# Output-layer products behind the transposes and the value products in TensorE's order of the latent loop

## The chip, the core and the metric

The kernel runs on one core of one Trainium2 chip. The metric is the device time of one execution in microseconds (us). Before the change it is 3001.16 us, the median of three runs (2992.91, 3001.16 and 3001.7 us).

The core has five engines with a queue each, which work through their instructions in order and meet only at semaphores: TensorE (PE; its weight loads are a row of their own, PEld), VectorE (DVE), ScalarE (ACT), GpSimd (POOL), and SyncE (SP), which issues DMAs.

## The reference, cut to what matters

The program is a small language model tower: n-gram embeddings, a retention layer, a mixture of experts, an attention layer, and last a latent attention with a large output layer. The change lies in that last one, for 2 batches of 1024 tokens, 8 groups of 16 heads, and 100 latents:

```python
qk = einsum('bsghd,blgd->bghsl', q, kc) * 128 ** -0.5
att = softmax(qk, axis=-1)                                  # over 100 latents
z = einsum('bghsl,blgd->bsghd', att, vc).reshape(b, s, 16384)
zn = l2norm(z, 16384) * wz_g1
h1 = silu(zn @ wz_w1 + wz_b1)                               # 16384 -> 256
h1n = l2norm(h1, 256) * wz_g2
out = silu(h1n @ wz_w2 + wz_b2)
```

## The kernel before, in words

`latent` ends with a loop over 512 steps. A step `n` is one head of one half batch (512 tokens): `steps[n] = (q, c, j)`, with `q` one of 52 fives of heads (26 for each batch, the last of a batch with 3 heads), `c` the half and `j` the head in its five. A regular five takes ten steps, five for each half. I number them i = 0 to 9, so that j is i modulo 5; 49 of the fives are regular in this sense, and the rest of the steps (22) are the two short fives and the last full one, which is mixed with the last short one.

The weights are folded: for a head, `share` is its latent values times the output layer's weights (100 rows by 256), so that the hidden row `ps_h` is a sum over heads of `share` times the transposed attention. `z` is needed for its norm only.

What TensorE does in a step, each in a function of its own:

- `score(k)`, three products of 500 columns for one tile of 128 tokens and five heads. Scores run ahead by 4 to 8 steps and stand in steps i = 0, 1, 2, 3, 5, 6, 7, 8. They write `ps_s[k % 2]`.
- `make_wk` (step i = 9, ten products of 100 columns) and `make_share` (i = 3, 4 and 8, four, four and two products of 256 columns), which make the folded weights of the next five in the bank of `ps_s` that is free.
- `add(n)`, the six output-layer products of head n into `ps_h` (125 or 100 rows by 512 columns). Four of them read the high part of `attT[n % 2]` and wait for `attT_high`, the last two read the low part and wait for `attT_ready`. The fifth head of a full five has none (its rows are packed behind the other four), so there is no `add` in steps i = 4 and 9: 412 adds of six, 2472 products.
- `turn(n + 1)`, four transposes of the next head's attention into `ps_t`. There is one `ps_t`, so it waits until the low part of head n has been read out of it (`attT_ready` of n).
- `reduce_heads(n)`, three products for z of head n into `ps_z`. It waits for `attT_ready` of n and for the squares of head n - 1.

What the others do for it, in their own order in step n:

- ACT: the high parts of new weights (`high_wk`, `high_share`), `high(n + 1)` (L2111, copies `ps_t` to the high part of `attT`), the exponentials of the tile scored in this step (L2092), `square(n)` (L2118), `copy_last` (L2101).
- DVE: `shift(k)` of the tile scored in this step (L1905 the maxima, L1910 their subtraction, both out of `ps_s`), the low parts of new weights (`low_wk` L1938, `low_share` L1944), `total(k - 1)` (L1917, and the reciprocal L1919), then `low(n + 1)` (L1925, releases `attT_ready`), and in step i = 5 `mean_wq` (L1930 and L1932). In the stretch in which the first batch's result is worked out, further small instructions for a Newton root stand behind `low` in steps i = 4 and 9.
- POOL: `weight(k - 1)` (L1860, behind the reciprocal), `add_squares(n - 1)` (L1873), and the scaling of weights.

All of this is one fixed order, written out by the loops; there is no planner. TensorE's loop is the one that the change touches.

Of the kernel before, what the change touches and what calls it, by code (L numbers as in the profile page):

```python
# [1330 lines left out]
def latent(nc, io, keep):  # L1331
# [10 lines left out]
    with ExitStack() as ctx:  # L1342
# [337 lines left out]
        with ExitStack() as late:  # L1680
            m2 = Core(nc, late, "latm")
            K = B * NS
# [74 lines left out]
            def due(n, stage):  # L1757

                return [(i, b, c) for i, (b, c) in enumerate(units) if when(b, c, stage) == n]
# [12 lines left out]
            def spare_bank(n):  # L1772

                return ps_s[:, (last_scored(n) + (1 if scored(n) else 0)) % 2]

            def free_from(n):

                return n + 1 if scored(n) else n + 2
# [416 lines left out]
            def _(e):  # L2195
                def free_spare(n):

                    if n in wk_at:
                        e.wait_ge(s["wk_ready"], START + wk_at[n] + 1)
                    if n in share_at:  # L2200
                        q, i = share_at[n]
                        e.wait_ge(s["share_ready"], START + pieces_before(q) + i + 1)
                    if n < ENDING[0]["norm"]:
                        for i, b, c in due(n, "norm"):
                            e.wait_ge(s["norm_kept"], START + i + 1)
                        for i, b, c in due(n, "wide"):
                            e.wait_ge(s["h_scaled"], START + i + 1)
                        for i, b, c in due(n, "power"):
                            e.wait_ge(s["power_kept"], START + i + 1)
                        for i, b, c in due(n, "result"):  # L2210
                            e.wait_ge(s["pre_ready"], START + i + 1)

                def score(k):

                    q, c, i = tile_of(k)
                    tile, cols = q // NQ * TB + 4 * c + i, slice(0, heads_of(q) * L)
                    if i == 0:
                        e.wait_ge(s["wk_ready"], START + q + 1)
                    if k >= 2:
                        e.wait_ge(s["shifted"], START + k - 1)  # L2220
                    for i, (x_part, w_part) in enumerate(PARTS):
                        mm = e.matmul(ps_s[:, k % 2, cols], xr[:, x_part, tile * P:(tile + 1) * P], wk[:, q % 2, w_part, cols],  # L2222
                                      start=(i == 0), stop=(i == 2))
                    mm.then_inc(s["scores_ready"], 1)

                def make_wk(q, bank):
                    e.wait_ge(s["wq_ready"], START + q + 1)
                    for j in range(heads_of(q)):
                        mm = e.matmul(bank[:, j * L:(j + 1) * L], wq[:, j, :], kcT[:, group(q, j), :], start=True, stop=True)  # L2229
                    mm.then_inc(s["wk_made"], 1)  # L2230
# [23 lines left out]
                def add(n):  # L2254

                    (q, c, j), w = steps[n], width(n)
                    if full(q) and j == QH - 1:
                        return
                    if j == 0:
                        e.wait_ge(s["share_ready"], START + pieces_before(q + 1))  # L2260
                        if full(q):
                            e.wait_ge(rows_in[q % 2], 16 * (QH - 1) * sum(1 for i in range(q + 1) if full(i) and i % 2 == q % 2))
                    if n % NS in (0, QH) and n >= NS:
                        e.wait_ge(s["h_kept"], START + 2 * c + 2)
                    e.wait_ge(s["attT_high"], START + n + 1)
                    for a_part, w_parts in ((0, (0, 1)), (1, (0,))):
                        if a_part == 1:
                            e.wait_ge(s["attT_ready"], START + n + 1)
                        for f in range(2):
                            for w_part in w_parts:  # L2270
                                cols = slice(j * FF2 + f * P, j * FF2 + (f + 1) * P)
                                mm = e.matmul(ps_h[:, f, c, :], share[0:w, q % 2, w_part, cols], attT[0:w, n % 2, a_part],  # L2272
                                              start=(n % NS in (0, QH) and (a_part, w_part) == (0, 0)),
                                              stop=(n + 1 == half_done(q // NQ, c) and a_part == 1), skip_group_check=True)
                    mm.then_inc(s["added"], 1)

                def reduce_heads(n):

                    q, c, j = steps[n]
                    e.wait_ge(s["squared"], START + n)  # L2280
                    e.wait_ge(s["attT_ready"], START + n + 1)
                    for i, (v_part, a_part) in enumerate(PARTS):
                        mm = e.matmul(ps_z[:], vc[:, v_part, group(q, j)], attT[0:L, n % 2, a_part], start=(i == 0), stop=(i == 2))  # L2283
                    mm.then_inc(s["z_ready"], 1)
# [66 lines left out]
                for n in range(-LEAD, END):  # L2351
                    for made in (n - 2, n - 1):
                        if made >= -LEAD and free_from(made) == n:
                            free_spare(made)
                    for k in scored(n):
                        score(k)
                    if n in wk_at or n in share_at:
                        e.wait_ge(s["shifted"], START + last_scored(n) + (0 if scored(n) else 1))
                    if n in wk_at:
                        make_wk(wk_at[n], spare_bank(n))  # L2360
                    if n in share_at:
                        make_share(*share_at[n], spare_bank(n))
                    if n <= scored_at[KT - 1]:
                        if any(due(n, stage) for stage in ("norm", "wide", "power", "result")):
                            e.wait_ge(s["shifted"], START + last_scored(n) + (0 if scored(n) else 1))
                        tail(n)
                    if 0 <= n < K:
                        add(n)
                    if 0 <= n + 1 < K:
                        turn(n + 1)  # L2370
                    if 0 <= n < K:
                        reduce_heads(n)
                    if n > scored_at[KT - 1]:
                        e.wait_ge(s["shifted"], START + KT)
                        tail(n)
# [104 lines left out]
```

## Time and profile before

| | |
|---|---|
| median of three runs | 3001.16 us |
| span of the profiled execution | 3028.8 us |
| mean granted TensorE clock | 0.963 |
| PE busy | 2763.4 us, 91% |
| PEld, DVE, ACT, POOL busy | 2254.7, 2304.7, 1750.5, 2066.4 us |
| latent loop | about 1385 us to the end |

The profile is of one execution, whose span is 27.6 us above the median; no other time of that execution is shown. Matmuls are pipelined and their ends are modelled, so a PE that is busy all the time may still have waited inside a group of matmuls: the distance between the starts of two groups tells more than the busy time does.

### The profile page before, as it was taken

Reading aid. Unit: us, or ns where it says so; the run is one execution under the profiler, and the core shown is the slowest. Engines: PE = TensorE matmul, PEld = TensorE weight load, DVE = VectorE, ACT = ScalarE, POOL = GpSimd, SP = SyncE. Lnnn points to the kernel's source line nnn. Section 1 sums busy time; section 2 is a strip of 40 time slices with the busy share of each in tenths; the row PEclk is TensorE's granted clock in tenths of the full one; section 3 lists DMA queues with packets and bytes.
Section 4 is the critical chain, followed back from the end, with each engine's and each line's share of the span. In section 5 each row is a group of like instructions: output and inputs, shape, how many; then the busy total and the mean of one; then the engine's idle time right before and its main releaser. Section 6 shows DMA issues by size and latency. Waiting matters only on the chain.

```text
span 3028.8 us, 44705 instructions
## 1 busy us (share of the span) xinstructions
PE 2763.4 (91%) x14694; PEld 2254.7 (74%) x14726; DVE 2304.7 (76%) x4021; ACT 1750.5 (58%) x3390; POOL 2066.4 (68%) x1503
## 2 busy tenths in 40 slices
PE   1698887888999999689999999999999999999998
PEld 1366665776888888568888888888777787788886
DVE  1599888436666666578888888888888888888885
ACT  0498877335666666346665655665555555566553
POOL 7199876105777777347777777777777777677773
PEclk7799999798999999899999999999999999999998
DMA  2011000000000000100111101111010101111100
GB/s 83 15 24 27 22 22 8 29 29 1 1 1 1 1 1 1 64 32 33 35 46 35 45 32 35 46 35 43 33 34 32 46 32 35 39 45 35 38 27 8
DMA packets 44691, 87.00 MB, mean 29 GB/s; under 512 B 10676, under 2 KB 24780, under 8 KB 43824
## 3 DMA queue, kind: packets, MB, share of 16 engines
q1 hardware_dynamic: 42928, 81.00, 8.3%
q0 software_dynamic: 1536, 3.15, 0.4%
q8 instruction: 121, 1.98, 0.3%
q14 instruction: 106, 0.87, 0.1%
HBM read 64.44 MB, written 1.05 MB: 22 GB/s over the span
## 4 chain that ended last, share of the span: by engine, by line
PE 47%; DVE 5%; issue 3%; POOL 1%; ACT 1%; POOLq 0%; ACTq 0%; DVEq 0%
PE lat_ps_h L2272 17%; PE lat_ps_z L2283 10%; PE lat_ps_s L2222 8%; PE lat_ps_t L2251 7%; PE lat_ps_s L2238 3%; PE lat_ps_s L2229 2%; POOL lat_zz L1873 1%; DVE latm_attT L1925 1%; DVE latm_sc L1910 1%; DVE latm_top L1905 1%; DVE latm_tot L1917 1%; DVE lat_wq_sum L1930 0%; DVE lat_share L1944 0%; ACT lat_zsq L2118 0%; ACT lat_share L2132 0%
## 5 line engine op out<-in xcount | busy, mean ns | idle before, releaser
L1860 POOL TENSOR_TENSOR latm_att<-latm_sc,latm_tot 128x500 f32<-128x500 f32 (+1 forms) x416 | 421.5, 1013 | 433.1 <-DVE latm_tot L1919 422.3
L2272 PE MATMUL lat_ps_h<-latm_attT,lat_share 125*128 125x512 f32 (+1 forms) x2472 | 682.8, 408 | 22.3 <-DVE latm_attT L1925 19.0
L1873 POOL TENSOR_TENSOR lat_zz<-lat_zz,lat_zsq 128x512 f32<-128x512 f32 x507 | 657.0, 1296 | 20.4 <-ACT lat_zsq L2118 13.0
L2111 ACT CAST latm_attT<-lat_ps_t 125x512 fp32r<-125x512 f32 (+1 forms) x512 | 301.8, 589 | 618.4 <-PE lat_ps_t L2251 618.4
L2272 PEld LDWEIGHTS lat_ps_h<-latm_attT,lat_share 125*128 125x128 f32 (+1 forms) x2472 | 460.2, 189 | 150.4 <-DVE latm_attT L1925 45.6
L2283 PE MATMUL lat_ps_z<-latm_attT,lat_vc 100*128 100x512 f32 x1536 | 483.9, 423 | 0.2 <-ACT lat_zsq L2118 0.2
L1067 POOL TENSOR_SCALAR mha_probs<-mha_probs,mha_inv 128x1024 f32<-128x1024 f32 x128 | 364.7, 2850 | 112.3 <-DVE mha_inv L1288 112.3
L1925 DVE TENSOR_TENSOR latm_attT<-lat_ps_t,latm_attT 125x512 fp32r<-125x512 f32 (+1 forms) x512 | 347.9, 680 | 102.9 <-ACT latm_attT L2111 102.5
L2222 PE MATMUL lat_ps_s<-lat_wk,lat_xr 128*128 128x500 f32 (+1 forms) x1248 | 350.3, 389 | 11.7 <-PEq L97 4.8
L371 POOL TENSOR_TENSOR ret_probs<-ret_probs,ret_shared 128x1024 f32<-128x1024 f32 x128 | 306.5, 2428 | 46.7 <-ACT ret_probs L587 46.7
L2251 PEld LDWEIGHTS lat_ps_t<-ident,latm_att 128*125 128x125 f32 (+1 forms) x2048 | 283.4, 174 | 64.1 <-POOL latm_att L1860 16.7
L2251 PE MATMUL lat_ps_t<-ident,latm_att 128*125 128x128 f32 (+1 forms) x2048 | 313.9, 275 | 1.8 <-DVE latm_attT L1925 1.7
L2118 ACT ACTIVATE lat_zsq<-lat_ps_z 128x512 f32<-128x512 f32 x512 | 302.6, 591 | 14.3 <-PE lat_ps_z L2283 4.7
L1910 DVE TENSOR_TENSOR latm_sc<-lat_ps_s,latm_top 128x500 f32<-128x500 f32 (+1 forms) x416 | 278.8, 670 | 14.3
L1905 DVE TENSOR_REDUCE latm_top<-lat_ps_s 128x5 f32<-128x500 f32 (+1 forms) x416 | 277.1, 666 | 15.6 <-PE lat_ps_s L2222 3.9
L2222 PEld LDWEIGHTS lat_ps_s<-lat_wk,lat_xr 128*128 128x128 f32 x1248 | 235.1, 190 | 68.2 <-issue 6.8
L2092 ACT ACTIVATE latm_sc<-latm_sc 128x500 f32<-128x500 f32 (+1 forms) x416 | 256.6, 618 | 48.5 <-DVE latm_sc L1910 48.5
L1917 DVE TENSOR_REDUCE latm_tot<-latm_sc 128x5 f32<-128x500 f32 (+1 forms) x416 | 272.8, 656 | 1.5 <-ACT latm_sc L2092 1.5
L2283 PEld LDWEIGHTS lat_ps_z<-latm_attT,lat_vc 100*128 100x128 f32 x1536 | 251.2, 190 | 22.6 <-ACT lat_zsq L2118 0.4
L1295 DVE TENSOR_TENSOR mha_probsT<-mha_psT,mha_probsT 128x512 fp32r<-128x512 f32 x256 | 164.6, 684 | 95.7 <-ACT mha_probsT L1222 95.7
L1222 ACT CAST mha_probsT<-mha_psT 128x512 fp32r<-128x512 f32 x256 | 138.0, 590 | 155.3 <-PE mha_psT L1135 154.2
L1119 PE MATMUL mha_psS<-mha_keys,mha_xr 128*128 128x512 f32 x768 | 209.1, 407 | 1.2 <-ACT mha_probs L1213 1.2
(375 smaller groups left out, 4783.4 us busy)
## 6 DMA issues: line engine op xcount, KB each, us to landing
lat_w_in<-in_w_fives SPq DMA_DIRECT2D x52, 640.0 KB, 4.2
lat_wq_in<-in_wq_fives SPq DMA_DIRECT2D x52, 320.0 KB, 2.9
lat_share<-lat_share SPq DMA_DIRECT2D x200, 50.0 KB
ret_qk_head<-ret_qk_parts SPq DMA_DIRECT2D x256, 32.0 KB, 2.0
moe_w<-in_W SPq DMA_DIRECT2D x2, 1024.0 KB, 5.4
ret_xpos<-in_xpos_q SPq DMA_DIRECT2D x1, 1024.0 KB
ret_xpos<-in_xpos_k SPq DMA_DIRECT2D x1, 1024.0 KB
latw_wkv<-in_Wkv SPq DMA_DIRECT2D x1, 1024.0 KB
```

Source lines behind the costliest of these rows:

```text
L371: nc.gpsimd.tensor_tensor(probs[:, k % 4].rearrange("p (j s) -> p j s", j=TB), probs[:, k % 4].rearrange("p (j s) -> p j s", j=TB), decay[ ...
L1067: nc.gpsimd.tensor_scalar(probs[:, step % 4], probs[:, step % 4], inv[:, step % TB:step % TB + 1], None, ALU.mult).then_inc(s["normed"], 1)
L1860: nc.gpsimd.tensor_tensor(att[:, k % SLOTS].rearrange("p (j l) -> p j l", j=QH)[:, 0:n, 0:L], sc[:, u, 0:n * L].rearrange("p (j l) -> p j ...
L1873: nc.gpsimd.tensor_tensor(dst, dst, zsq[:, n % 2], ALU.add).then_inc(s["zz_added"], 1)
L1905: e.tensor_reduce(top[:, k % 2, 0:n], src, AX.X, ALU.max).then_inc(s["topped"], 1)
L1910: e.tensor_tensor(sc[:, k % 3, 0:n * L].rearrange("p (j l) -> p j l", j=n), src, top[:, k % 2, 0:n].unsqueeze(2).to_broadcast([P, n, L]), ...
L1917: e.tensor_reduce(tot[:, u, 0:n], sc[:, u, 0:n * L].rearrange("p (j l) -> p j l", j=n), AX.X, ALU.add).then_inc(s["summed"], 1)
L1925: e.tensor_tensor(attT[0:w, n % 2, 1], ps_t[0:w, :], attT[0:w, n % 2, 0].bitcast(F32), ALU.subtract).then_inc(s["attT_ready"], 1)
L2222: mm = e.matmul(ps_s[:, k % 2, cols], xr[:, x_part, tile * P:(tile + 1) * P], wk[:, q % 2, w_part, cols], start=(i == 0), stop=(i == 2))
L2251: mm = e.transpose(ps_t[0:w, i * P:(i + 1) * P], att[:, (k + i) % SLOTS, j * ROWS:j * ROWS + w], ident[:])
L2272: mm = e.matmul(ps_h[:, f, c, :], share[0:w, q % 2, w_part, cols], attT[0:w, n % 2, a_part], start=(n % NS in (0, QH) and (a_part, w_part) ...
L2283: mm = e.matmul(ps_z[:], vc[:, v_part, group(q, j)], attT[0:L, n % 2, a_part], start=(i == 0), stop=(i == 2))
```

## The change

In TensorE's loop `add(n)` moves from in front of `turn(n + 1)` to behind `reduce_heads(n)`. No instruction is added or taken away, and no other engine's order changes.

```diff
@@ TensorE's loop in latent @@
                         tail(n)
-                    if 0 <= n < K:
-                        add(n)
                     if 0 <= n + 1 < K:
                         turn(n + 1)
                     if 0 <= n < K:
                         reduce_heads(n)
+                        add(n)
                     if n > scored_at[KT - 1]:
```

## Rows read from the trace of the kernel before

**Rows 1.** Busy time by stretch: us; PE, PEld, DVE, ACT, POOL; clock; DMA.

```profile
1385.00:2080.00 695.00, 695.00 (x3550) 571.52 (x3551) 589.86 (x1051) 417.62 (x876) 535.36 (x468) 1.00 0.11 39
...
2190.00:2660.00 470.00, 450.43 (x2304) 366.16 (x2304) 403.19 (x722) 269.17 (x558) 340.63 (x295) 1.00 0.11 37
...
2935.00:3028.80 93.80, 79.39 (x424) 65.69 (x422) 54.05 (x147) 36.57 (x71) 39.60 (x37) 0.89 0.02 6
```

**Rows 2.** Line L1925 (`low`), from 1385 us to 2960 us: idle before, waiters (us, times).

```profile
  ACT latm_attT L2111: 87.3, 265
...
  PEld lat_ps_h L2272: 44.5, 60
  PE lat_ps_h L2272: 19.0, 23
```

**Rows 3.** Timeline of PE from 1802 us: start, length, line, operation.

```profile
1802.79 1.25 PE L2229 MATMUL lat_ps_s<-lat_kcT,lat_wq 128*128 128x100 f32 x10
...
1808.27 0.85 PE L2222 MATMUL lat_ps_s<-lat_wk,lat_xr 128*128 128x500 f32 x3
1808.96 1.56 PE L2272 MATMUL lat_ps_h<-latm_attT,lat_share 125*128 125x512 f32 x6
1810.36 0.60 PE L2251 MATMUL lat_ps_t<-ident,latm_att 128*125 128x128 f32 x4
1810.71 0.94 PE L2283 MATMUL lat_ps_z<-latm_attT,lat_vc 100*128 100x512 f32 x3
1811.49 0.85 PE L2222 MATMUL lat_ps_s<-lat_wk,lat_xr 128*128 128x500 f32 x3
...
1818.79 1.03 PE L2238 MATMUL lat_ps_s<-lat_w_in,lat_vcg 128*100 128x256 f32 x4
1819.74 0.67 PE L2251 MATMUL lat_ps_t<-ident,latm_att 128*125 128x128 f32 x4
...
1828.07 1.81 PE L2272 MATMUL lat_ps_h<-latm_attT,lat_share 125*128 125x512 f32 x6
```

**Rows 4.** Timeline of DVE in the same stretch.

```profile
1804.69 0.68 DVE L1938 TENSOR_TENSOR lat_wk<-lat_ps_s,lat_wk 128x500 fp32r<-128x500 f32 x1 [1.09 <-ACT lat_wk L2125]
1805.29 0.68 DVE L1925 TENSOR_TENSOR latm_attT<-lat_ps_t,latm_attT 125x512 fp32r<-125x512 f32 x1
...
1818.91 0.69 DVE L1925 TENSOR_TENSOR latm_attT<-lat_ps_t,latm_attT 100x512 fp32r<-100x512 f32 x1 [0.33 <-ACT latm_attT L2111]
...
1823.87 0.19 DVE L1919 RECIPROCAL latm_tot<-latm_tot 128x5 f32<-128x5 f32 x1
...
1825.74 0.69 DVE L1932 SCALAR_TENSOR_TENSOR lat_wq_sum<-lat_wq_sum,lat_bq 128x5 f32<-128x5 f32 x1
1826.35 0.67 DVE L1905 TENSOR_REDUCE latm_top<-lat_ps_s 128x5 f32<-128x500 f32 x1
...
1828.34 0.19 DVE L1919 RECIPROCAL latm_tot<-latm_tot 128x5 f32<-128x5 f32 x1
1828.45 0.65 DVE L1925 TENSOR_TENSOR latm_attT<-lat_ps_t,latm_attT 125x512 fp32r<-125x512 f32 x1
```

**Rows 5.** Timeline of PEld: the weight load that waits in `add` at i = 7.

```profile
1829.15 0.30 PEld L2272 LDWEIGHTS lat_ps_h<-latm_attT,lat_share 125*128 125x128 f32 x2 [0.42 <-DVE latm_attT L1925]
```

**Rows 6.** Timeline of ACT in the same stretch.

```profile
1804.08 0.58 ACT L2125 CAST lat_wk<-lat_ps_s 128x500 fp32r<-128x500 f32 x1
...
1811.00 0.59 ACT L2111 CAST latm_attT<-lat_ps_t 125x512 fp32r<-125x512 f32 x1 [1.36 <-PE lat_ps_t L2251]
```

**Rows 7.** Timeline of POOL beside `mean_wq`.

```profile
1825.12 1.29 POOL L1873 TENSOR_TENSOR lat_zz<-lat_zz,lat_zsq 128x512 f32<-128x512 f32 x1
```

**Rows 8.** Line L1932 over the whole trace: length in ns, min/median/max.

```profile
L1932 DVE SCALAR_TENSOR_TENSOR lat_wq_sum<-lat_wq_sum,lat_bq x51: 165/684/1044, 1319.8 to 2926.6; 128x5 f32<-128x5 f32 x51
```

**Rows 9.** Timeline of PE where the first batch's root is worked out.

```profile
2202.35 0.74 PE L2272 MATMUL lat_ps_h<-latm_attT,lat_share 125*128 125x512 f32 x2 [0.83 <-DVE latm_attT L1925]
```

## The prediction

> **What bounds the kernel now.** I read the busy times by stretch first, for the latent loop alone. In the 695 us from 1385 us TensorE is busy for all of them and DVE for 590 (85%); where the first batch's result is worked out, from 2190 us, TensorE has 450 of 470 us and DVE 403 (86%); in the last 94 us TensorE has 79 [rows 1]. So TensorE sets the pace, with DVE close behind. Next the waits on `low`, the one result that every moved piece needs: in the loop the weight loads of `add` waited for it 60 times, 44.5 us in all, and 19.0 us of that shows as idle PE; `low` itself sat 87.3 us waiting for ACT's copy [rows 2]. These 44.5 us are most of what any reordering of TensorE could give back. Last the timelines. The reader is to see that in a regular step the groups start at fixed distances, with no gap [rows 3]: scores to add 0.69, add to turn 1.40, turn to reduce 0.35, reduce to scores 0.78, together 3.22 us, though the modelled lengths overlap by 0.16 us a group (1.56 against 1.40). That is TensorE's own pace. A wait hides in the length: the six products of `add` at i = 7 took 1.81 instead of 1.56 [rows 3], because the last two weight loads sat 0.42 us until `low` was done [rows 5]. So a regular five of ten steps already loses 0.25 us there.
>
> **What the change does to the deadlines.** Nothing is added or removed: 2472 add products, 2048 transposes and 1536 value products stay, with the same 3.22 us a step when nothing waits. No DMA moves: SP's queue waits for weights made and scaled, and those keep their place. What moves is when TensorE needs `low(n)`, and when DVE gets what `low(n)` stands behind.
>
> Cover from transpose to need. Before, between `turn(n)` and the first instruction that needs `low(n)` (the fifth product of `add(n)`) lie three value products, three scores and four adds: ten. Behind the change it is `turn(n + 1)`, and there lie three value products, six adds and three scores: twelve, 0.47 us more (two times 1.40 / 6). By this count alone the change helps.
>
> But `low(n)` doesn't hang on its transposes alone. In DVE's queue it stands behind `shift` and `total` of the tile scored one step earlier. From the start of a group of scores to the need of the `low` behind them it was 3.22 + 0.69 + 0.93 (four adds) = 4.84 us, and becomes 3.22 + 0.69 = 3.91 us. So `low` is due 0.93 us earlier, counted from the scores, in all steps whose need was in an `add`. Queued behind the waiting `turn` are then `reduce_heads`, `add` and the next scores, the last of which DVE waits for.
>
> **A regular step after.** Scores start at 0 and are there at 0.85; the next engine starts 0.04 us later (the transposes of 1810.36, 0.60 long, released ACT at 1811.00 [rows 3, 6]). DVE starts its maxima at 0.89, and `low` 2.10 us behind them, 0.65 long (1826.35 to 1828.45 [rows 4]): done at 3.64. To a transpose waiting for it I add 0.14 us (`low` ended at 1819.60, the transposes began at 1819.74 [rows 3, 4]): 3.78, against 3.91 wanted. No stall, with 0.13 us left; before the margin was about 1 us. The range of that return is 0.05 us (end of `low` at 1829.10, weight load at 1829.15 [rows 4, 5]) to perhaps 0.3.
>
> **The three places in a five where DVE is later than that.**
>
> 1. Weights at i = 4 (`make_share`, no scores, no add). From its start: done 1.03, ACT + 0.04 (1802.79 + 1.25 = 1804.04 to 1804.08), DVE's low part 0.61 later (1804.69), `low` 0.60 behind it (1805.29), 0.68 long, return 0.14 [rows 3, 4, 6]: 3.10 us. TensorE now wants it at 0.87 (the group, 1.03 less 0.16) + 0.35 + 0.78 + 0.69 = 2.69. Stall 0.41. Before there were 0.93 us more: none.
> 2. Weights at i = 9 (`make_wk`): 1.25 + 0.04 + 0.61 + 0.60 + 0.68 + 0.14 = 3.32, wanted at 1.09 + 0.35 + 0.78 + 0.69 = 2.91. Stall 0.41.
> 3. `mean_wq` at i = 5. Counted from the scores of that step, which come before the stall of place 1: `turn` 1.10, `reduce` 1.45, `add` 2.23, scores 3.63, `turn` 4.32, scores 6.85, `turn` wanted at 7.54. DVE: maxima 0.89, reciprocal 1.99 later (1826.35 to 1828.34), the next maxima 2.48 behind that reciprocal, with `low` and `mean_wq` between (1823.87 to 1826.35), so 5.36; `low` 2.10 + 0.65 on, 8.11; return, 8.25 [rows 4]. Stall 0.71. Before it was the 0.25 us.
>
> The 2.48 us of place 3 hold a tiny instruction of 5 columns that took 0.69 us and ended at 1826.43, when POOL's 1.29 us instruction of 1825.12 ended at 1826.41 [rows 4, 7]; over the trace it took 0.165 to 1.044 us [rows 8]. In the changed kernel POOL starts behind the same reciprocal, so I take the same 2.48; were the small instruction free, place 3 would cost 0.5 less, were it at its longest, 0.35 more. The Trainium skill, "SBUF — State Buffer", Who interferes with whom, says that VectorE and GpSimd share one pair of ports under an exclusive lock held for a whole instruction, the loser blocked. By that rule the small instruction ends with POOL's, and the trace agrees (0.02 us between the two ends); it speaks against this change, since a VectorE that no longer runs ahead pays such a block in full. By the rule place 3 is 0.71, without it 0.71 less 0.52 (0.69 less the shortest, 0.17).
>
> **Taken back.** The 0.25 us at i = 7, and 0.08 at i = 4: 0.95 between the two groups there instead of 0.87 [rows 3]. A five: 0.41 + 0.41 + 0.71 - 0.25 - 0.08 = +1.20 us.
>
> **Where the first batch's result is worked out** (some 15 fives), Newton instructions make DVE later still: PE sat idle for 0.83 us in the middle of one `add` [rows 9]. The lateness stays; only the slack in front of it shrinks, as in the other fives. I take the same 1.20, bounds 0.9 and 1.5. The 22 irregular steps I take at zero, give or take 3 us: their scores are shorter, their waits mixed.
>
> **The end.** From 2935 us PE is idle 14.4 us [rows 1]; there latency rules, and a `turn` that no longer stands behind the last two adds (0.47 us) is earlier. Some six such steps: -3 us, bounds 0 and -6.
>
> **The sum.** 49 x 1.20 = 58.8, less 3: +56 us. It is a difference of two schedules built from one execution with a span of 3028.8 us, 27.6 above the median; I put it on the median: 3001 + 56 = 3057 us.
>
> [...]
>
> **Rivals.**
>
> - *Faster.* What holds `low` is ACT's copy, not DVE's queue: it waited for ACT 265 times [rows 2], also at 1818.91 (0.33 us) [rows 4]. Then the cover of twelve decides, the waits in `add` go, and the gain is between 19 and 44.5 us: 2969. It decides if `shift` and `total` are done before the copy is, that is, if DVE gets its scores over 0.9 us before the transposes start, as it does now; against it, they now start only 0.69 us before. Chance 0.07.
> - *No change.* DVE's margin takes the 0.93 us up: 3001. It needs a margin in the three places that the timeline doesn't show. Chance 0.06.
> - *A smaller loss.* One of the three places goes free (the small instruction meets no POOL, or ACT's copies come sooner): +0.3 to +0.8 a five, 3013 to 3037. Chance 0.17.
> - *DVE becomes the bound.* The return is 0.3 us instead of 0.14. Then the regular step has no margin either; a stall puts the next scores off as well, so half of the 0.03 us lack shows in the regular steps, and the three places cost 0.16 more each, with the small instruction at its longest 0.35 more: 1.20 + 0.1 + 0.48 + 0.35 = 2.1 a five, +100 us, 3101. Chance 0.10, half of it below 3092, where only some of this comes.
>
> The forecast has 0.60 and a range of its own, +0.9 to +1.6 a five: 3042 to 3076. The range for 8 in 10 leaves out faster and no change below (0.13) and the worst of DVE above (0.05): 3012 to 3092. About 0.3% (9 us) is what a measurement of this kernel tells from no change: faster 0.07, same 0.07, slower 0.86.
>
> **What the changed profile would show.** PE idle before transposes (L2251), released by `low` (L1925), about three times a five, some 0.4, 0.7 and 0.4 us, where now `add` waits; no waits of `add` on `low`; a five longer by 1.2 us; DVE waiting for scores in front of its maxima (L1905) in regular steps, where it waits for ACT in front of `low` now. If transposes don't wait, the deadline argument is wrong; if they wait and the time is the same, the waits were there before, hidden in groups; if they wait in regular steps too, the return was mis-sized.

## The result, and the profile after

The changed kernel takes 3056.01 us (median of four runs, 3044.93 to 3056.24); the kernel before, run beside it, 2997.03 us. The ratio is 1.0192, with a 95% interval from 1.0170 to 1.0215: 59 us slower, where the prediction said 3057 us.

The rows of after that answer to those of before come from an execution of 3044.93 us, the fastest of the four and 11 us below the median. The profiled execution of before is slow ahead of the latent loop, whose first `make_wk` starts at 1325.5 us there and at 1284.6 us here, so whole spans can't be compared and I go by stretches of the loop. First the page: the busy time, and the chain that ended last; below them the same chain in the kernel before.

```profile
PE 2777.3 (91%) x14694; PEld 2250.9 (74%) x14726; DVE 2290.0 (75%) x4021; ACT 1796.4 (59%) x3390; POOL 2065.3 (68%) x1503
...
PE 37%; DVE 16%; issue 3%; ACT 2%; POOL 1%; POOLq 0%; DVEq 0%; ACTq 0%
```

```profile
PE 47%; DVE 5%; issue 3%; POOL 1%; ACT 1%; POOLq 0%; ACTq 0%; DVEq 0%
```

PE's busy time rose by only 14 us, and its share of the span is 91% in both. The chain is what moved: before, it ran 47% over PE and 5% over DVE. DVE has nothing more to do (2290 us against 2305), but 16% of the span now hangs on it.

The busy times by stretch (columns as in [rows 1]):

```profile
1385.00:2080.00 695.00, 679.15 (x3433) 550.07 (x3433) 562.44 (x1015) 424.86 (x847) 514.55 (x451) 1.00 0.11 38
2190.00:2660.00 470.00, 439.39 (x2209) 352.58 (x2208) 384.09 (x695) 269.33 (x537) 326.91 (x284) 0.99 0.11 35
```

In the same 695 us TensorE gets through 3433 instructions instead of 3550 [rows 1], 3.3% fewer, and has 16 us of idle time that it did not have. The granted clock is 1.00 in both, so it is not the clock. In the second stretch, where the first batch's root is worked out, it is 0.99 against 1.00: at 2404 and at 2650 us the clock dips to the lower of its two levels, 1.2 GHz (0.50 from 2404.5 to 2407 us), and in the kernel before it does not dip there. Who waits for `low` (us, times), from 1385 us to 2960 us:

```profile
  ACT latm_attT L2111: 2.4, 5
...
  PEld lat_ps_t L2251: 121.3, 153
  PE lat_ps_t L2251: 50.8, 104
```

Against [rows 2] all three have turned over. `low` no longer waits for ACT (2.4 us instead of 87.3); `add` no longer waits for `low` at all; in its place the transposes do, 153 times in the some 46 fives of the window, a little over three a five. DVE, for its part, now waits for TensorE's scores; these are the waits of the changed kernel from 1385 us to 2980 us (the last number is the longest):

```profile
DVE latm_top L1905 <- PE lat_ps_s L2222: 129.0, 187, 1.5
...
PEld lat_ps_t L2251 <- DVE latm_attT L1925: 123.4, 155, 2.5
```

The waits themselves, in one regular five, on PE's timeline:

```profile
1844.15 1.25 PE L2229 MATMUL lat_ps_s<-lat_kcT,lat_wq 128*128 128x100 f32 x10
...
1846.40 0.86 PE L2222 MATMUL lat_ps_s<-lat_wk,lat_xr 128*128 128x500 f32 x3
1847.39 0.70 PE L2251 MATMUL lat_ps_t<-ident,latm_att 128*125 128x128 f32 x4
1847.84 0.94 PE L2283 MATMUL lat_ps_z<-latm_attT,lat_vc 100*128 100x512 f32 x3
...
1853.23 0.85 PE L2222 MATMUL lat_ps_s<-lat_wk,lat_xr 128*128 128x500 f32 x3
1853.92 0.60 PE L2251 MATMUL lat_ps_t<-ident,latm_att 128*125 128x128 f32 x4
...
1860.52 1.03 PE L2238 MATMUL lat_ps_s<-lat_w_in,lat_vcg 128*100 128x256 f32 x4
...
1862.52 0.85 PE L2222 MATMUL lat_ps_s<-lat_wk,lat_xr 128*128 128x500 f32 x3
1863.54 0.70 PE L2251 MATMUL lat_ps_t<-ident,latm_att 128*125 128x128 f32 x4 [0.18 <-DVE latm_attT L1925]
1864.00 0.95 PE L2283 MATMUL lat_ps_z<-latm_attT,lat_vc 100*128 100x512 f32 x3
...
1869.38 0.85 PE L2222 MATMUL lat_ps_s<-lat_wk,lat_xr 128*128 128x500 f32 x3
1870.69 0.70 PE L2251 MATMUL lat_ps_t<-ident,latm_att 128*125 128x128 f32 x4 [0.46 <-DVE latm_attT L1925]
1871.15 0.94 PE L2283 MATMUL lat_ps_z<-latm_attT,lat_vc 100*128 100x512 f32 x3
```

Read the distances, not the bracketed idle time. From scores to transposes it is 0.69 in a regular step (1853.23 to 1853.92); at place 2 it is 0.99, at place 1 1.02, at place 3 1.31. The stalls are 0.30 (place 2), 0.33 (place 1) and 0.62 us (place 3), and the brackets show none, 0.18 and 0.46 of them: the modelled length of the scores covers some 0.16 of each, and the 0.13 us left at place 2 has no bracket. A second cost stands behind each: transposes that waited take 0.70 instead of 0.60 us, and the next group starts 0.45 or 0.46 instead of 0.36 us later. The next `make_wk` starts at 1877.00: a five of 32.85 us. The same distance before is 31.73 us. Over the regular fives outside the stretch of the root the distance is 32.81 to 32.85 us, against 31.72 to 31.76.

DVE and POOL around place 3:

```profile
1865.41 0.19 DVE L1919 RECIPROCAL latm_tot<-latm_tot 128x5 f32<-128x5 f32 x1
...
1866.66 1.28 POOL L1873 TENSOR_TENSOR lat_zz<-lat_zz,lat_zsq 128x512 f32<-128x512 f32 x1
1866.93 1.04 DVE L1932 SCALAR_TENSOR_TENSOR lat_wq_sum<-lat_wq_sum,lat_bq 128x5 f32<-128x5 f32 x1
...
1867.89 0.67 DVE L1905 TENSOR_REDUCE latm_top<-lat_ps_s 128x5 f32<-128x500 f32 x1
...
1869.99 0.65 DVE L1925 TENSOR_TENSOR latm_attT<-lat_ps_t,latm_attT 125x512 fp32r<-125x512 f32 x1
```

The 5-column instruction lasts 1.04 us and ends at 1867.97, POOL's at 1867.94. `low` follows 2.10 us behind the maxima of 1867.89, ends at 1870.64, and the transposes start at 1870.69.

### The profile page after: what moved, and what is told of

Read it like the earlier page. It is cut to its first block, busy times and chain, and to the rows that moved or that the text cites. A ratio compares the mean times of both kernels' runs of the same rounds, so it can differ in the third digit from the quotient of the medians.

```text
span 3043.0 us, 44706 instructions
## 1 busy us (share of the span) xinstructions
PE 2777.3 (91%) x14694; PEld 2250.9 (74%) x14726; DVE 2290.0 (75%) x4021; ACT 1796.4 (59%) x3390; POOL 2065.3 (68%) x1503
## 3 DMA queue, kind: packets, MB, share of 16 engines
HBM read 64.44 MB, written 1.05 MB: 22 GB/s over the span
## 4 chain that ended last, share of the span: by engine, by line
PE 37%; DVE 16%; issue 3%; ACT 2%; POOL 1%; POOLq 0%; DVEq 0%; ACTq 0%
PE lat_ps_h L2272 14%; PE lat_ps_z L2283 7%; PE lat_ps_t L2251 5%; PE lat_ps_s L2222 5%; DVE latm_attT L1925 4%; PE lat_ps_s L2238 4%; DVE latm_sc L1910 2%; DVE latm_top L1905 2%; DVE latm_tot L1917 2%; PE lat_ps_s L2229 2%; DVE lat_share L1944 1%; DVE lat_wq_sum L1930 1%; DVE lat_wk L1938 1%; ACT lat_share L2132 1%; ACT lat_wk L2125 1%
## 5 line engine op out<-in xcount | busy, mean ns | idle before, releaser
L2272 PE MATMUL lat_ps_h<-latm_attT,lat_share 125*128 125x512 f32 (+1 forms) x2472 | 646.6, 397 | 0.0
L2272 PEld LDWEIGHTS lat_ps_h<-latm_attT,lat_share 125*128 125x128 f32 (+1 forms) x2472 | 467.4, 189 | 111.2
L2251 PEld LDWEIGHTS lat_ps_t<-ident,latm_att 128*125 128x125 f32 (+1 forms) x2048 | 273.0, 175 | 164.6 <-DVE latm_attT L1925 130.1
L2251 PE MATMUL lat_ps_t<-ident,latm_att 128*125 128x128 f32 (+1 forms) x2048 | 326.8, 282 | 65.1 <-DVE latm_attT L1925 58.7
L1925 DVE TENSOR_TENSOR latm_attT<-lat_ps_t,latm_attT 125x512 fp32r<-125x512 f32 (+1 forms) x512 | 336.7, 658 | 8.6 <-ACT latm_attT L2111 8.2
```

The lines of the kernel that those rows point to most:

```text
L1925: e.tensor_tensor(attT[0:w, n % 2, 1], ps_t[0:w, :], attT[0:w, n % 2, 0].bitcast(F32), ALU.subtract).then_inc(s["attT_ready"], 1)
L2251: mm = e.transpose(ps_t[0:w, i * P:(i + 1) * P], att[:, (k + i) % SLOTS, j * ROWS:j * ROWS + w], ident[:])
```

## The experiments

All times are medians; the kernel before took 2999.75 to 2999.95 us beside them. "Five" is the distance between the starts of two `make_wk` groups in regular fives; it is 31.74 us before and 32.83 us after.

### Which piece of TensorE's order carries the loss

**Only the transposes ahead of `add`** (label e11, against the changed kernel):

```diff
                     if 0 <= n + 1 < K:
                         turn(n + 1)
                     if 0 <= n < K:
-                        reduce_heads(n)
                         add(n)
+                        reduce_heads(n)
```

> One part of the change alone: the transposes in front of add, the value products behind it. Theory: the transposes of head n + 1 are due 0.93 us earlier as in the changed kernel, and that alone makes the loss: 3050 to 3062 us. Rival (the value products in front of add make some of it): 3015 to 3040.

Measured 3053.17 us, ratio 1.0188 [1.0164, 1.0213], a five of 32.80 us: the loss of the whole change. Its transposes wait as often: between 1400 and 2050 us their weight loads waited 60 times for `low`, 41.0 us in all, in the changed kernel 60 times and 40.5 us, and they stall at the same three places (0.98, 1.03 and 1.30 us from scores to transposes). Moving the value products adds nothing to it.

**Only the value products ahead of `add`** (e12): in front of the transposes there stand first `reduce_heads(n)`, then `add(n)`.

```diff
-                    if 0 <= n + 1 < K:
-                        turn(n + 1)
                     if 0 <= n < K:
                         reduce_heads(n)
                         add(n)
+                    if 0 <= n + 1 < K:
+                        turn(n + 1)
```

> The other part alone: the value products in front of add, the transposes behind it. Between the transposes of a head and the value products that need its low part lie three scores alone, so here ACT's copy and low decide, in every step: 0.60 + 0.04 + 0.62 + 0.68 + 0.06 = 2.00 us from the start of the transposes, against 0.36 + 0.68 = 1.04 wanted; with the slower start behind a wait 1.06 lost in 8 steps of a five, 0.9 and 0.7 in the two others, 9.6 in all, 0.5 of it for waits that were there before: 3440 to 3480 us. If VectorE's queue were the only thing that low hangs on, nothing of that would be lost: under 3060.

Measured 3467.53 us, ratio 1.1583 [1.1553, 1.1613], a five of 41.6 us. The timeline of one step, all engines:

```profile
1799.72 0.59 ACT L2111 CAST latm_attT<-lat_ps_t 125x512 fp32r<-125x512 f32 x1 [2.62 <-PE lat_ps_t L2251]
...
1800.72 0.59 ACT L2118 ACTIVATE lat_zsq<-lat_ps_z 128x512 f32<-128x512 f32 x1
...
1801.36 0.96 PE L2283 MATMUL lat_ps_z<-latm_attT,lat_vc 100*128 100x512 f32 x3 [0.99 <-ACT lat_zsq L2118]
...
1803.56 0.60 PE L2251 MATMUL lat_ps_t<-ident,latm_att 128*125 128x128 f32 x4
...
1804.19 0.59 ACT L2111 CAST latm_attT<-lat_ps_t 125x512 fp32r<-125x512 f32 x1 [2.62 <-PE lat_ps_t L2251]
```

It is a closed ring: ACT's copy waits for the transposes, the squares stand behind the copy and the exponentials in ACT's queue, the value products wait for the squares, `add` and the transposes for the value products. Once round takes 4.47 us (1799.72 to 1804.19). Eight such steps and the two without exponentials and `add`, of 2.9 us each (the value products of 1810.34 and 1813.23), are 41.6 us. The time is the one expected, but not by the cause expected. That was `low`, with 2.00 us from transposes to value products; here it is 2.28 (1799.08 to 1801.36), and the squares end last: between 1400 and 2050 us value products waited 110 times for them and 31 times for `low`. So the two halves of the change are not two gains to be added: the value products may go ahead only where the transposes do.

### The three places

**The old order at the three places, the new one elsewhere** (e1). `place(n)` is i; at i = 0, 5 and 7 `add` stands in front again.

```diff
+                    if 0 <= n < K and place(n) in (0, 5, 7):
+                        add(n)
                     if 0 <= n + 1 < K:
                         turn(n + 1)
                     if 0 <= n < K:
                         reduce_heads(n)
+                    if 0 <= n < K and not place(n) in (0, 5, 7):
                         add(n)
```

> The changed kernel with add back in front of the transposes in steps i = 0, 5 and 7 of a regular five, the new order in all other steps. Theory (low is due 0.93 us earlier counted from the scores, and only three places of a five are later than that): the stalls of about 0.34, 0.31 and 0.63 us are gone, and the 0.25 us wait of before at i = 7 shrinks to 0.1: 2980 to 2992 us, a little below the 2997 of before. Rival (the new order costs TensorE a little in every step, from another succession of groups): five of eight adds still stand in it, so five eighths of 59 us remain: about 3034.

Measured 3009.94 us (11 runs), ratio 1.0030 [1.0017, 1.0042], a five of 31.8 to 31.9 us. This gives back 46 of the 56 us (3056 less 3000 us), but it missed the 2980 to 2992 us expected, and not by chance. PE, ACT and DVE from 1731 us (the added lines shift the numbers by 3: L2254 are the transposes, L2114 ACT's copy, L1928 `low`):

```profile
1731.88 0.59 ACT L2114 CAST latm_attT<-lat_ps_t 125x512 fp32r<-125x512 f32 x1 [1.89 <-PE lat_ps_t L2254]
...
1732.38 0.84 PE L2225 MATMUL lat_ps_s<-lat_wk,lat_xr 128*128 128x500 f32 x3
1732.50 0.69 DVE L1928 TENSOR_TENSOR latm_attT<-lat_ps_t,latm_attT 125x512 fp32r<-125x512 f32 x1 [0.25 <-ACT latm_attT L2114]
...
1733.24 0.70 PE L2254 MATMUL lat_ps_t<-ident,latm_att 128*125 128x128 f32 x4
```

Where an old step is followed by a new one, its transposes come late and the next ones early: between them lie three value products and three scores, six products instead of twelve. There `low` waits for ACT's copy, 0.25 us, not for DVE's queue. Scores to transposes is 0.86 instead of 0.68, and the transposes are slow again, 0.10. Twice a five (it is the same at 1748.32) that is 0.56 us, and 31.28, the sum of a five's distances without any wait, plus 0.56 is the 31.84 measured. The first rival named this mechanism; it exists where the cover is short. Against the kernel before that makes 3 us over the 34 regular fives outside the root's stretch; the 12 long fives in that stretch are 8.5 us longer together. Four of them hold a short dip of the granted clock to 0.50 (at 2175, 2315, 2386 and 2625 us), which the kernel before doesn't have there. What a dip costs can be read off two fives that are equal in the kernel before, one with and one without it: 36.79 and 35.60 us here (before 35.58 and 35.57), 37.86 and 36.66 in e5 (before 36.27 and 36.26), so 1.2 us. Four of them would be some 5 of the 8.5 us, by estimate.

**The new order at the three places alone** (e2), the same edit with `not in` for `in`.

> The complement: the new order in steps i = 0, 5 and 7 alone, the old one elsewhere. Theory: each of the three places is 3.91 us from the scores in front of it, as in the changed kernel, so all three stalls stay: 3048 to 3056 us. Rival (an even cost in every add that is moved): three eighths of 59 us: about 3019.

Measured 3069.34 us, ratio 1.0239 [1.0220, 1.0259], a five of 33.04 us: worse than the whole change, and above the 3048 to 3056 us expected. So the three places alone make a loss of the full size and more. Their stalls are those of the changed kernel: from scores to transposes 0.98, 1.04 and 1.30 us, where it has 0.98, 1.03 and 1.29 (in fives from 1713 and 1721 us). The 0.2 us more a five come from i = 4, where the old order keeps its own wait: from `make_share` to the value products it is 0.96 + 0.43 us as in the kernel before, and 0.86 + 0.36 in the changed one. That is 7 of the 13 us more; 5 us lie in the stretch of the root, where five fives hold a dip of the clock instead of two.

### What makes place 3

**POOL's instruction beside `mean_wq` made short** (e5). Of the squares of one head in ten, that of i = 4, only 8 of 512 columns are added, so the norm in the output lacks the rest.

```diff
-                        nc.gpsimd.tensor_tensor(dst, dst, zsq[:, n % 2], ALU.add).then_inc(s["zz_added"], 1)
+                        few = 8 if place(n) == 4 else BANK
+                        nc.gpsimd.tensor_tensor(dst[:, 0:few], dst[:, 0:few], zsq[:, n % 2, 0:few], ALU.add).then_inc(s["zz_added"], 1)
```

> The changed kernel, in which GpSimd adds only 8 of 512 columns of the squares of head i = 4 (the rest of that head's squares is left out of the norm), so that nothing long runs on GpSimd beside the small instruction of mean_wq. Theory with the shared port: that instruction takes 0.17 instead of about 1.0 us, the next maxima start some 0.8 us earlier, place 3 goes: 3022 to 3030 us. Rival (the small instruction is slow for another reason, GpSimd doesn't matter): 3056.

Measured 3018.99 us, ratio 1.0068 [1.0047, 1.0088], a five of 32.11 to 32.17 us; 3 us below what was expected. The small instruction over the whole trace (min/median/max in ns), first in this kernel (L1936), then in the changed one:

```profile
L1936 DVE SCALAR_TENSOR_TENSOR lat_wq_sum<-lat_wq_sum,lat_bq x51: 164/165/1047, 1291.5 to 2919.8; 128x5 f32<-128x5 f32 x51
```

```profile
L1932 DVE SCALAR_TENSOR_TENSOR lat_wq_sum<-lat_wq_sum,lat_bq x51: 166/1037/1060, 1278.9 to 2940.9; 128x5 f32<-128x5 f32 x51
```

Its median falls from 1.037 to 0.165 us with nothing changed on DVE. The stall of place 3 goes as a whole, 0.62 + 0.10 us; 32.83 less 0.72 is 32.11. Places 1 and 2 stay (0.35 and 0.30 us). One instruction of POOL, met at the wrong time, was 37 of the 56 us.

**`mean_wq` one step earlier, in the changed kernel** (e4): in step i = 4, ahead of the new weights; POOL's first scaling of the weights, whose result it reads, goes one step ahead too.

```diff
-            wq_at = {(begins[q - 1] - (9 if q == FIVES - 1 else 7) if q > 1 else 1 - LEAD): q for q in range(1, FIVES)}
+            wq_at = {(begins[q - 1] - (9 if q == FIVES - 1 else 8) if q > 1 else 1 - LEAD): q for q in range(1, FIVES)}
...
                         shift(k)
+                    if n - 2 in wq_at:
+                        mean_wq(wq_at[n - 2])
...
                         low(n + 1)
-                    if n - 2 in wq_at:
-                        mean_wq(wq_at[n - 2])
```

> The changed kernel with mean_wq one step earlier, at the head of step i = 4 (and the scaling in front of it at i = 2), where VectorE sat 1.3 us waiting for ACT's copy of the new weights. Theory: place 3 goes (0.73 us with the slower transposes behind the wait), while the low part of the new weights at i = 4 comes up to 0.4 us later and place 1 grows by as much: 3026 to 3042 us. Rival (VectorE's total work is what counts, wherever mean_wq stands): 3056.

Measured 3026.16 us, ratio 1.0094 [1.0072, 1.0117], a five of 32.5 us. Place 3 is gone, but place 1 grew; PE there:

```profile
1838.22 0.84 PE L2222 MATMUL lat_ps_s<-lat_wk,lat_xr 128*128 128x500 f32 x3
1839.62 0.70 PE L2251 MATMUL lat_ps_t<-ident,latm_att 128*125 128x128 f32 x4 [0.56 <-DVE latm_attT L1925]
```

The small instruction still meets POOL (1.03 us at 1837.34), and ends in front of the low part of the new weights: 1.40 us from scores to transposes where it was 1.02.

**The same move in the kernel before** (e6).

> The kernel before with the same move of mean_wq. Theory: the wait of add at i = 7 (0.25 us a five) goes, and low at i = 4 has 0.9 us to spare: 12 us less, 2983 to 2992 us. Rival: VectorE's work is the same, and the wait only moves to i = 5: 2997 to 3000.

Measured 2973.45 us, ratio 0.9917 [0.9899, 0.9934], better than expected and faster than both kernels. Its five is 31.50 us: the 0.25 us at i = 7 are won, as there `low` is no longer late. From 31.74 that makes 8 us over the 34 regular fives outside the root's stretch; in that stretch the 12 long fives are 20 us shorter together. Who waits for `low` from 2150 us to 2699 us, in the kernel before and in this one:

```profile
  PEld lat_ps_h L2272: 31.4, 29
  PE lat_ps_h L2272: 18.7, 22
```

```profile
  PEld lat_ps_h L2272: 7.6, 11
  PE lat_ps_h L2272: 3.1, 8
```

24 us of waits in the weight loads are gone there, where DVE is latest. That a rare instruction out of the way is worth more in that stretch than in the others was not expected.

### Making `low` earlier

**`low` ahead of `total` on DVE, in the changed kernel** (e3):

```diff
-                    for k in finished(n)[-1:]:
-                        total(k)
                     if 0 <= n + 1 < K:
                         low(n + 1)
+                    for k in finished(n)[-1:]:
+                        total(k)
```

> The changed kernel with low in front of total and its reciprocal in VectorE's queue. Theory (what low stands behind in VectorE's queue decides): low is 0.8 us earlier, place 3 (behind mean_wq, 0.63 us) goes; places 1 and 2 stay, since in steps 4 and 9 there is no total in front of low: 3018 to 3032 us. Rival (the one ps_t and ACT's copy decide, whatever VectorE's order): 3056. A second rival: total comes late now, weight and the attention of the next five with it, and the loss moves to the first transposes of a five: 3050 or more.

Measured 3031.16 us, ratio 1.0099 [1.0077, 1.0121], a five of 32.26 to 32.40 us. Place 3 goes, since `low` passes the 0.8 us of `total`; places 1 and 2 keep their 0.35 and 0.30 us, as no scores and no `total` stand in front of `low` there. It is the work on new weights, alone, that makes them.

**The same in the kernel before** (e7).

> The kernel before with low in front of total, the edit that gave 25 us back in the changed order. Theory: in the old order low waits for ACT's copy, not for VectorE's queue, so nothing is won, and total, mean_wq and the next maxima come later: behind mean_wq low is 0 to 0.6 us a five later: 2997 to 3027 us. Rival (low before total is better in any order): 2985 or less.

Measured 3082.18 us, ratio 1.0293 [1.0268, 1.0318], a five of 33.45 to 33.68 us: far slower than expected. Its waits from 1400 us to 2050 us show a new one:

```profile
DVE latm_attT L1925 <- ACT latm_attT L2111: 81.3, 117, 1.2
...
PE lat_ps_s L2238 <- POOL lat_vcg L1850: 21.4, 20, 1.2
```

In the old order the transposes come late, so `low` waits for ACT's copy, and `total`, the reciprocal and POOL's `weight` now wait behind it. POOL's queue runs late, and `make_share` waits 1.07 us a five (21.4 us in 20 waits) for the scaled values that stand in that queue; in a five the value products at i = 0 come 0.40 us late and an `add` 0.28 us besides. No run separated POOL's queue from the rest. Put ahead of work that was ready, an instruction that must wait anyway only holds that work up.

**Everything ahead of its deadline** (e8): the changed kernel with `low` before `total`, `mean_wq` as in e4, and in i = 4 and 9 the turn, the value products, ACT's copy and `low` in front of the new weights. In TensorE's loop (further down `turn` and `reduce_heads` are left out where `ahead` holds; ACT's and DVE's loops are changed in the same way):

```diff
+                    ahead = not scored(n) and (n in wk_at or n in share_at) and place(n) >= 0
+                    if ahead:
+                        turn(n + 1)
+                        reduce_heads(n)
                     if n in wk_at:
                         make_wk(wk_at[n], spare_bank(n))
```

> The changed order, and what low stands behind taken away in all three places: low in front of total; in steps i = 4 and 9 the transposes, the value products, high and low in front of the new weights; mean_wq in step i = 4 behind low. Theory: a regular five takes 31.3 to 31.5 us, the sum of the groups' distances, against 31.74 before and 32.83 in the changed kernel: 2970 to 2985 us. Rival (a single ps_t can't be turned round faster, some stall stays in each of the three places): 3010 or more.

Measured 3014.10 us, ratio 1.0056 [1.0039, 1.0073], a five of 32.15 to 32.30 us. The aim was reached and the time was not: no transposes wait for `low` between 1400 and 2050 us. The next thing is late instead, the squares of i = 4 and 9, and the value products of the step behind wait for them: from transposes to value products it is 0.78 us at i = 5 and 0.62 at i = 0, where it is 0.36 elsewhere. POOL, ACT and PE at i = 5 (L1876 adds the squares, L2124 makes them, L2292 are the value products):

```profile
1737.07 2.70 POOL L1876 TENSOR_TENSOR lat_zz<-lat_zz,lat_zsq 128x512 f32<-128x512 f32 x2
1738.44 0.60 ACT L2124 ACTIVATE lat_zsq<-lat_ps_z 128x512 f32<-128x512 f32 x1
...
1739.09 0.96 PE L2292 MATMUL lat_ps_z<-latm_attT,lat_vc 100*128 100x512 f32 x3 [0.19 <-ACT lat_zsq L2124]
```

**And the squares ahead too** (e10): e8, with ACT's `square(n)` in front of the high parts of the new weights in i = 4 and 9.

```diff
                     if ahead:
                         high(n + 1)
+                        square(n)
```

> The kernel of e8_all_early (32.2 us a five), with ACT's squares of steps i = 4 and 9 in front of the high part of the new weights. In e8 the value products of the next step waited for those squares, 0.42 us at i = 5 and 0.27 at i = 0, since ACT stood at the new weights, which I had moved behind the transposes. Theory: with them ahead a five takes 31.3 to 31.6 us: 2972 to 2988 us. Rival (the last stalls are of the single ps_t, and only change their name): 3010 or more.

Measured 3059.71 us, ratio 1.0206 [1.0183, 1.0229], a five of 33.1 to 33.3 us, where it should have been faster than e8. ACT and POOL at i = 9 (L2131 is the high part of the new weights):

```profile
1723.77 2.69 POOL L1876 TENSOR_TENSOR lat_zz<-lat_zz,lat_zsq 128x512 f32<-128x512 f32 x2
1725.14 0.60 ACT L2124 ACTIVATE lat_zsq<-lat_ps_z 128x512 f32<-128x512 f32 x1 [1.54 <-POOL lat_zz L1876]
1725.63 0.57 ACT L2131 CAST lat_wk<-lat_ps_s 128x500 fp32r<-128x500 f32 x1
```

ACT stands still for 1.54 us: the two square buffers are in use until POOL has added the first of them, and POOL stands behind `weight`, which stands behind the reciprocal. ACT waited for POOL 104.1 us in 650 us (118 times), 9.6 us in e8. With it wait the new weights on ACT and then on DVE, and the transposes.

### Between the two orders

**Four adds in front, two behind** (e13): the four products that read the high part before the transposes, the two that read the low part behind the value products. The second argument of `add` says which.

```diff
+                    if 0 <= n < K:
+                        add(n, 0)
                     if 0 <= n + 1 < K:
                         turn(n + 1)
                     if 0 <= n < K:
                         reduce_heads(n)
-                        add(n)
+                        add(n, 1)
```

> Between the two orders: the four high products of add in front of the transposes, its two low products behind the value products. Theory (what counts is how far behind the scores low is due, 4.84 us in the kernel before, 3.91 in the changed one): low is due at 4.84 again, so the 59 us are gone; the cover from transposes to need is twelve products instead of ten, which can only help: 2983 to 2999 us. Rival (transposes that wait cost more than products that wait, or the order of groups costs TensorE time by itself): 3010 to 3040.

Measured 2989.37 us (12 runs), ratio 0.9971 [0.9957, 0.9985]: 0.3% or some 9 us faster than before, as expected, with a five of 31.47 to 31.56 us. This puts the 0.94 us of four adds back in front of the deadline. PE at the one place in a five that still waits:

```profile
1826.65 1.10 PE L2272 MATMUL lat_ps_h<-latm_attT,lat_share 125*128 125x512 f32 x4
1827.70 0.70 PE L2251 MATMUL lat_ps_t<-ident,latm_att 128*125 128x128 f32 x4
1828.16 0.94 PE L2284 MATMUL lat_ps_z<-latm_attT,lat_vc 100*128 100x512 f32 x3
```

From adds to transposes 1.05 instead of 0.94, and 0.10 for slow transposes: 0.21 us a five, against 0.41 before. In the stretch of the root its 12 long fives take what they take in the kernel before, within 0.1 us together, where the changed kernel takes 17.8 us more. The deadline, not the order as such, is what costs. e6 and e13 were not tried together.

## Why the prediction was right

**The deadline.** It holds. `low` due 0.93 us earlier turned a margin into three stalls a five, at the three places named, and the waits in `add` went. e13 moves the deadline back by the four adds and keeps the rest of the change, and the loss is gone.

**The regular step.** No stall, as said. In the step of 1853.92 `low` ended 0.25 us before the transposes started (1853.02 + 0.65 = 1853.67):

```profile
1853.02 0.65 DVE L1925 TENSOR_TENSOR latm_attT<-lat_ps_t,latm_attT 125x512 fp32r<-125x512 f32 x1
```

```profile
1853.72 0.60 PEld L2251 LDWEIGHTS lat_ps_t<-ident,latm_att 128*125 128x125 f32 x4
```

The return was mis-sized: taken as 0.14 us, it is 0.05 or 0.06 (1870.64 to 1870.69, and 1847.33 to 1847.39), the low end of the range given. The 0.14 was read from the transposes of a half's first head, where `turn` waits for three semaphores (`weighted`, `copied` and `attT_ready`); at the three places it waits for one. That this makes the difference is likely and was not tested. So the margin is 0.19, not 0.13 us, and the rival in which DVE becomes the bound, which rested on 0.3 us, was far off. The prediction had no row for the weight loads of the transposes: the first of them started at 1853.72, only 0.05 us behind the end of `low`, so for a load that is to be done ahead of its transposes there is hardly any margin left.

**The three places, term by term.** Place 1: 0.41 predicted, 0.33 measured. Place 2: 0.41 and 0.30. Place 3: 0.71 and 0.62. Each is 0.08 to 0.11 too large, and 0.08 is the return. Not in the sum at all were the slow transposes behind each wait, 0.09, 0.10 and 0.10 us. [Rows 3] had one such case, the transposes of 1819.74 with 0.67 us; I read the wait there, 0.08, and not the length. Together 1.54 us where the sum had 1.53: two errors, of 0.28 and 0.29 us, that cancel, which is luck.

**Taken back.** 0.25 at i = 7 and 0.09 at i = 4, and 0.07 for the slow transposes there, so 0.41 instead of 0.33. A further 0.01 to 0.04 comes from distances that differ by 0.01 us a group. The five: +1.09 us, where +1.20 was predicted.

**The stretch of the root.** Taken at 1.20 a five, with bounds of 0.9 and 1.5. There the distances between the starts of `make_wk` grew by 17.8 us over the 12 fives that took more than 32 us before, 1.48 a five: the upper bound. Two of them hold a dip of the granted clock, which costs some 1.2 us each by the estimate made with e1; without them it would be 15.4 us, 1.28 a five, close to the 1.20 taken. PE was busy for 439 of 470 us there, instead of 450. That the Newton instructions eat the margin of steps which have one elsewhere is argued from their place behind `low`, and no run took them away. That the deadline makes the loss there too is shown by e13, in which these 12 fives are as long as before.

**The sum.** The 50 distances between the 51 groups of `make_wk` split it. The 34 of regular fives outside the root's stretch are 1.09 us longer each, 37 us together, and the 12 in it 17.8 us. The first is 1.4 and the last 1.0 us longer, and of the two others, where the batch changes, one is the same and one 1.0 us shorter. That is 56.3 us, against 58.8 predicted for 49 equal fives: too much in each five outside the root, too little in it, and again the two nearly cancel; the dips of the clock were no term of it. From the last `make_wk` to the end of the span it is 97.7 us before (2931.1 to 3028.8) and 96.5 after (2946.5 to 3043.0), 1.2 us less where 3 were taken, at a granted clock of 0.89 and 0.91, so part of that can be the clock. The medians differ by 59 us, with an interval from 51 to 64; the two traces alone give 55. That the forecast of 3057 us came out within 1 us is more than its terms deserve.

**The small instruction.** Taken at 0.69 us it was at its longest in most fives, 1.04; yet the 2.48 us from reciprocal to next maxima came out as said (1865.41 to 1867.89), because it now started earlier against POOL's instruction. What counts is when POOL ends. By the rule of the Trainium skill, "SBUF — State Buffer", Who interferes with whom, VectorE and GpSimd hold the shared ports for whole instructions; the traces agree in both: the ends lie 0.03 us apart, and with POOL's instruction made short the small one took 0.165 us. The prediction gave place 3 without that block as 0.71 less 0.52; without it the stall is zero, so it gave the block too small a share. The Trainium skill, "Perfetto Trace Analysis", Identifying the Most-Contended Engine, takes the busy share of the weight loads, beside the share of peak arithmetic, for judging TensorE's headroom. That share was 82% before (571.5 of 695 us [rows 1]) and 79% after (550 of 695 us), while the time rose: what it shows here is waiting, and not room for more work.

**The rivals.** *Faster* and *no change* are refuted as the whole, but the mechanism of the first, ACT's copy deciding, is real where only six products lie between two groups of transposes (e1, and e7 in another form). The *smaller loss* is what e5, e4 and e3 make by hand: 3019, 3026 and 3031 us, within the 3013 to 3037 given for it.

**What stays open.** Why e2's five is 33.04 and not 32.83 was read from its distances, not separated by a run, and what it and e1 lose in the root's stretch beyond the dips was not taken apart. Why the clock dips there in the changed kernel and in e1, e2, e3, e5, e11 and e13, and not in the kernel before or the other runs, is open too. In e7 the late queue of POOL was seen in the waits, and no run took it away alone.

## What to carry to other kernels

A move in one engine's order has to be judged by the deadline it sets for the result that stands in another engine's in-order queue, counted from the event that starts that queue; the number of instructions between producer and consumer misleads (twelve instead of ten here, and 2% slower). When a wait is removed, the next queue in the ring is what to look at: `low` early made the squares late (e8), the squares early made ACT stand for POOL (e10), and `total` late made POOL late (e7). The gain in this loop was elsewhere: a rare instruction moved away from where its engine is late (e6) gives 26 us, against the 19.0 us of idle PE [rows 2] that stood behind `low` (44.5 us in the weight loads).

## What was not expected of the hardware

Four transposes that begin behind a wait take 0.70 us instead of 0.60, and the next group starts 0.10 us later: a wait of the transposes cost a tenth of a microsecond more than its own length, at each of the places in the changed kernel, in e1, e3, e4, e5 and in e13. The row of weight loads shows a difference that goes with it. In the regular step the loads start at 1853.72, 0.20 us ahead of their transposes; where the transposes wait for `low`, both start at 1870.69:

```profile
1870.69 0.51 PEld L2251 LDWEIGHTS lat_ps_t<-ident,latm_att 128*125 128x125 f32 x4 [0.90 <-DVE latm_attT L1925]
```

That the load which no longer runs ahead is the tenth is argued from this row, not shown by a run. It does not hold for every wait of TensorE: value products that waited for squares in e8 took 0.96 us instead of 0.94, and the next group came 0.02 or 0.03 us later. A wait that a trace shows as 0.18 us idle was 0.43 us of lost time.

A DVE instruction of 5 columns took between 0.164 and 1.06 us, by where POOL's 1.28 us instruction stood beside it, and moving it a step ahead (e4) did not free it (1.03 us). In place 3, where DVE sets the deadline, the 0.87 us that it took longer was a stall of 0.62 us and the 0.10 behind it (e5).
